# First scores in fp32, statistics copied between partition halves, and a later second z quarter in a chain of four layers

## The chip, the cores and the metric

One core of one Trainium2 chip. The metric is the device time of one execution in microseconds (us); the kernel is compiled once and its inputs lie in the device's memory.

## The reference

Input x is (8, 64, 16, 16), fp32. Four layers follow one another:

```
L0:  q, k (8 rows), v (32 rows) = W x + b;  a = softmax(q^T k);  x = gamma (Wo (v a^T) + bo) + x
L1:  the same with v of 64 rows and no output matrix:            x = x + v a^T
L2:  out = relu(batch_norm(x));  out = conv3x3(out, E0 sign(w0))
     out = relu(batch_norm(out)); x = conv3x3(out, E1 sign(w1)) + x      E = mean |w|
L3:  per 16 channel positions: mean and 4x4 covariance over all pixels of 4 quarters of the
     channels, Cholesky factor, triangular solve, then a 4x4 weight and a bias
```

The batch norms take mean and variance of a channel over all 8 images, so everything before them must be done first; the covariance is such a point too.

## The kernel before, in words

The 8 images are 4 pairs: partitions 0 to 63 hold the 64 channels of images 0 to 3, partitions 64 to 127 those of images 4 to 7, and a pair is 256 columns (a "quarter" of the 1024). The two attention layers make 8 turns (ITERS = 8; turn i is pair i % 4 of layer i // 4). The order of the work on each engine is written out by hand; semaphores join the engines.

An attention turn: TensorE projects (project, L602: an fp32 matmul of 128 weight columns gives queries and keys of both images in each of four blocks of 32 rows). VectorE evicts with the bias (first_parts, L917, to the tile cut). The value is split in three bf16 parts by two subtractions (later_parts: POOL L352, and for pair 0 VectorE L922). TensorE selects and repeats the parts (replicate, L612), VectorE casts them to bf16 (queries_keys, L931, tile qk). TensorE makes the scores (scores, L638) and their transpose (scores_t, L655). VectorE takes the maxima of rows (maxima, L902), ScalarE the exponentials' sums and their logarithm (totals, L468), POOL splits maxima and logarithms in parts (max_parts, ln_parts). TensorE turns them to rows (shifts_to_rows, L675), ScalarE evicts the rows (shift_rows, L493), TensorE adds them to the transposed scores (end of scores_t, L668), ScalarE exponentiates (exps, L484), TensorE multiplies with the values (mix, L685) and VectorE adds the shortcut (add_shortcut, L943). value_weights (TensorE L586, ScalarE L457) folds Wo and gamma into the values' weights and stands ahead of totals(0, 0) on ScalarE.

TensorE's order at the start is L717 to L734: fillers (keep_warm, matmuls whose result nobody reads), project(0), project(1), a filler, replicate(0), value_weights, scores(0), project(2), replicate(1), values(0), scores(1), project(3), fillers, shifts_to_rows(0), scores_t(0), replicate(2), values(1). Then the loop over 8 turns (L735 to L753): project(i+3), scores(i+2), shifts_to_rows(i+1), mix(i), values(i+2), replicate(i+3), scores_t(i+1). VectorE's loop is L983 to L1004; at i = 5 it also sums |w| of both convolutions (weight_sum, L897), at i = 6 it runs power_of_two(1) and mean_squares (L963; it reads TensorE's weight_means, L707).

Statistics: VectorE's bn_stats gives six numbers per partition and quarter (tile stats), for the first batch norm from L957 and L1007, for the second from L1032. TensorE's combine (L755) copies each half's six numbers to all partitions of the same channel by a matmul with 0/1 weights, in two parts: three quarters and the last one. bn_aggr (L1036) makes mean and variance. POOL raises the variance to the power -0.5 (L424) while VectorE makes z = (x - mean) * gain for two quarters (L1041). ScalarE writes the fp16 high parts of the convolution's input (L536, L541), VectorE the low parts (act L1015 or L1024, then L1026), TensorE convolves (L775): 9 taps of the high part, then 9 of the low part, a quarter's steps beginning 6 steps behind those of the quarter it is paired with.

Of the kernel before, what the change touches and what calls it, by code (L numbers as in the profile page):

```python
# [22 lines left out]
P = 128  # L23
B, C, H, W = 8, 64, 16, 16
G = 2
# [25 lines left out]
M2 = 2  # L51

WARM = (4, 8, 4, 1, 1, 13)
# [4 lines left out]
WARM_START = (6, 1, 2)  # L58
# [5 lines left out]
 P_BIAS3) = range(11)  # L64
P_W3 = 11
# [14 lines left out]
K_OWN = K_EPSN + Q * Q  # L80
K_COLS = K_OWN + G * P

# [5 lines left out]
def constants():  # L88
# [17 lines left out]
    for g in range(G):  # L106
        k[:, K_OWN + g * P:K_OWN + (g + 1) * P] = same_c * (part[:, None] // C == g)
# [17 lines left out]
def build(nc, x, attn_w, params, consts, select, conv_w, out):  # L125
    with ExitStack() as ctx:
# [19 lines left out]
        vt = sb("vt", [P, 2, CH, P])  # L146
        total = sb("total", [P, 2, G * CH])
# [5 lines left out]
        stats = [sb(f"stats{n}", [P, 6 * k]) for n, k in ((0, PAIRS), (1, PAIRS))]  # L153
# [60 lines left out]
        pb_mean = banks[4]  # L214
# [14 lines left out]
        rep_mm, qk_out = sem("rep_mm"), sem("qk_out")  # L229
        v_mm, v_out = sem("v_mm"), sem("v_out")  # L230
# [14 lines left out]
        comb_mm = sem("comb_mm")  # L245
# [44 lines left out]
        def proj(i):  # L290

            return (banks[7] if i in (1, 3) else pb_pv)[:, N:2 * N]
# [30 lines left out]
        def _(sp):  # L323
            sp.dma_start(xs[0][:, quarter(0)], x[:, quarter(0)]).then_inc(x_in[0], 16)
            sp.dma_start(prm[:], params).then_inc(prm_in, 16)
            sp.dma_start(xs[0][:, quarter(1)], x[:, quarter(1)]).then_inc(x_in[1], 16)
# [17 lines left out]
        def _(pool):  # L344
# [7 lines left out]
            def later_parts(i):  # L352

                pool.wait_ge(part0_out, i + 1)
                pool.wait_ge(part2_out, i)
                some = cut[PART_ROWS[1]:P, i]
                nc.gpsimd.tensor_tensor(some, some, tops(some), ALU.subtract).then_inc(part1_out, 1)  # L357
                pool.wait_ge(part1_out, i + 1)
# [28 lines left out]
            pool.wait_ge(part2_out, 2)  # L387
# [4 lines left out]
            pool.wait_ge(part2_out, 3)  # L392
# [4 lines left out]
            pool.wait_ge(part2_out, 4)  # L397
            max_parts(2)
            for i in range(1, ITERS - 1):
                if i == ITERS - 2:  # L400
# [5 lines left out]
                ln_parts(i + 1)  # L406
                pool.wait_ge(shift_out, i + 2)
                if PAIRS <= i + 3 < ITERS:
                    later_parts(i + 3)
                    pool.wait_ge(part2_out, i + 4)  # L410
                if i + 2 < ITERS:
                    max_parts(i + 2)
# [37 lines left out]
        def _(act):  # L450
            act.dma_start(aw[:, A_P0:A_V0], attn_w[:, A_P0:A_V0]).then_inc(p0_in, 16)
            act.dma_start(aw[:, A_V0:A_P1], attn_w[:, A_V0:A_P1]).then_inc(vo0_in, 16)
# [47 lines left out]

            value_weights()
# [80 lines left out]
        def _(pe):  # L582
# [19 lines left out]
            def project(i):  # L602
# [3 lines left out]
                if i >= 2:  # L606

                    pe.wait_ge(part0_out, i - 1 if i < PAIRS else i)
                w = A_P0 if i < PAIRS else A_P1
                mm(proj(i), aw[:, w:w + P], x_of(i), start=True, stop=True).then_inc(proj_mm, 1)  # L610

            def replicate(i):  # L612

                pe.wait_ge(part2_out, i + 1)
                if i == 0:
                    pe.wait_ge(half_in, 16)
                else:
                    pe.wait_ge(qk_out, i)
# [575 lines left out]
```

## Time and profile before

| | us |
|---|---|
| median of 2 runs | 70.45 (70.28 to 70.62) |
| the profiled execution | 69.08 |
| span of its instructions | 67.3 |
| TensorE / VectorE / ScalarE / POOL busy | 57.7 / 48.5 / 42.7 / 22.8 |

The profile is that of one execution. Its span goes from the first to the last instruction; the execution's time has 1.8 us more around it. PE is TensorE, PEld its weight loads, DVE VectorE, ACT ScalarE, POOL GpSimd. An fp32 matmul shows as two matmul instructions (passes). A matmul's duration contains its latency, so neighbouring matmuls overlap in the rows.

### The profile page before, as it was taken

How to read it: one execution, taken by the hardware profiler on the slowest of the kernel's cores; microseconds unless marked ns; L12 is line 12 of the kernel's file. 1: busy time of each engine (PE TensorE's matmuls, PEld its weight loads, DVE VectorE, ACT ScalarE, POOL GpSimd, SP SyncE). 2: the span in 40 equal slices, each digit the busy share in tenths (PEclk: the TensorE clock that was granted, in tenths of full speed). 3: DMA queues.
4: the chain of work that ended last, by engine and by line, in shares of the span. 5: the costliest groups of instructions: out<-in, count | busy, mean ns of one | idle time of the engine just before them, and what ended most of it. 6: DMA issues, size and time to landing. Idle time of an engine off the chain costs nothing.

```text
span 67.3 us, 1827 instructions
## 1 busy us (share of the span) xinstructions
PE 57.7 (86%) x645; PEld 35.1 (52%) x648; DVE 48.5 (72%) x131; ACT 42.7 (63%) x130; POOL 22.8 (34%) x69
## 2 busy tenths in 40 slices
PE   5997858779999999999899899899799999989700
PEld 2242533535373544655366457299676897943300
DVE  0029699789787979878699853799949997477430
ACT  0710398979999898989999493380018883266430
POOL 6100724783283736438243008700016000009100
PEclk9999999999999999999999999999999999999996
DMA  0987920000000000000000000000000000000035
GB/s 0 251 252 211 393 117 0 0 0 0 0 0 0 15 0 0 5 0 5 0 0 0 0 10 0 0 0 10 0 0 0 10 0 10 0 0 0 0 125 186
DMA packets 2168, 2.69 MB, mean 40 GB/s; under 512 B 368, under 2 KB 1520, under 8 KB 2160
## 3 DMA queue, kind: packets, MB, share of 16 engines
q1 hardware_dynamic: 1872, 2.39, 10.8%
q10 hardware_dynamic: 288, 0.20, 0.9%
q8 instruction: 5, 0.08, 0.5%
q14 instruction: 3, 0.02, 0.1%
HBM read 2.06 MB, written 0.52 MB: 38 GB/s over the span
## 4 chain that ended last, share of the span: by engine, by line
PE 42%; DVE 30%; ACT 10%; issue 9%; POOL 4%; POOLq 1%; DVEq 0%; ACTq 0%
PE bank L696 8%; PE bank L775 7%; DVE shift L910 6%; ACT bank L474 5%; PE bank L600 4%; DVE qk L934 4%; PE bank L610 4%; PE bank L758 3%; DVE cut L920 3%; PE bank L634 3%; PE bank L650 3%; ACT probs L490 2%; DVE wabs L900 2%; POOL rstd L424 2%; ACT conv_in L536 2%
## 5 line engine op out<-in xcount | busy, mean ns | idle before, releaser
L474 ACT ACTIVATE bank<-bank,shift 128x256 f32<-128x256 f32 x32 | 14.3, 447 | 1.9 <-DVE shift L910 1.8
L910 DVE TENSOR_REDUCE shift<-bank 128x2 f32<-128x512 f32 x16 | 10.4, 685 | 1.4 <-PE bank L650 1.3
L600 PE MATMUL bank<-const-bfloat16-1.0 128*128 128x512 bf16 x33 | 9.6, 425 | 0.9 <-PEq L1180 0.8
L775 PE MATMUL bank<-conv_in,taps 64*64 64x240 f16 (+2 forms) x288 | 9.2, 266 | 0.5 <-ACT conv_in L536 0.4
L696 PE MATMUL bank<-probs,vt 128*64 128x256 f32 x64 | 9.2, 389 | 0.3
L775 PEld LDWEIGHTS bank<-conv_in,taps 64*64 64x64 bf16 x288 | 8.4, 106 | 1.2 <-issue 0.8
L490 ACT ACTIVATE probs<-bank 128x512 f32<-128x512 f32 x16 | 8.6, 590 | 0.6 <-PE bank L671 0.5
L920 DVE TENSOR_SCALAR cut<-bank,prm 128x256 f32<-128x256 f32 x8 | 3.9, 481 | 6.2 <-PE bank L610 6.2
L357 POOL TENSOR_TENSOR cut<-cut 64x256 f32<-64x256 f32 x7 | 4.3, 613 | 7.5 <-DVE cut L920 5.0
L474 ACT ACTIVATION_READ_ACCUMULATOR bank<-bank,shift 128x1 f32 x32 | 6.5, 204 | 0.0
L696 PEld LDWEIGHTS bank<-probs,vt 128*64 128x64 f32 x64 | 5.1, 136 | 2.4 <-issue 1.3
L610 PE MATMUL bank<-x,aw 128*128 128x256 f32 x16 | 6.1, 467 | 0.1
L600 PEld LDWEIGHTS bank<-const-bfloat16-1.0 128*128 128x128 bf16 x36 | 3.8, 114 | 4.3 <-issue 1.8
L934 DVE CAST qk<-bank 128x512 bf16<-128x512 f32 x8 | 5.5, 684 | 0.2 <-PE bank L620 0.2
L650 PE MATMUL bank<-qk 64*128 64x256 bf16 x32 | 3.1, 274 | 1.6 <-DVE qk L934 1.6
L360 POOL TENSOR_TENSOR cut<-cut 32x256 f32<-32x256 f32 x7 | 4.3, 613 | 0.6
L610 PEld LDWEIGHTS bank<-x,aw 128*128 128x128 f32 x16 | 2.6, 206 | 3.3 <-issue 1.7
L940 DVE COPY vt<-bank 128x256 f32<-128x256 f32 x8 | 3.4, 420 | 0.8 <-PE bank L634 0.6
L1026 DVE SCALAR_TENSOR_TENSOR conv_in<-act,conv_in 128x256 f16<-128x256 f32 x8 | 3.4, 425 | 0.6 <-ACT conv_in L536 0.3
L378 POOL TENSOR_TENSOR shift<-shift 128x4 f32<-128x4 f32 x8 | 1.6, 203 | 6.2 <-ACT shift L481 5.5
L666 PE MATMUL bank<-qk 64*128 64x256 bf16 x32 | 3.1, 274 | 0.6 <-DVE cut L920 0.6
L498 ACT ACTIVATE shift_t<-bank 128x256 bf16<-128x256 f32 x8 | 3.1, 384 | 0.9 <-PE bank L682 0.8
(131 smaller groups left out, 95.4 us busy)
## 6 DMA issues: line engine op xcount, KB each, us to landing
cw<-conv_w SPq DMA_DIRECT2D x2, 288.0 KB, 3.7
x<-x_in SPq DMA_DIRECT2D x4, 128.0 KB, 2.8
out<-res SPq DMA_DIRECT2D x2, 256.0 KB, 2.2
kst<-consts SPq DMA_DIRECT2D x1, 428.0 KB, 4.6
aw<-attn_w ACTq DMA_DIRECT2D x1, 128.0 KB, 2.4
aw<-attn_w SPq DMA_DIRECT2D x1, 128.0 KB, 3.4
half<-select SPq DMA_DIRECT2D x1, 96.0 KB, 2.8
kst<-consts SPq DMA_DIRECT2D x1, 64.5 KB, 3.1
```

The costliest lines, as they stand in the source:

```text
L357: nc.gpsimd.tensor_tensor(some, some, tops(some), ALU.subtract).then_inc(part1_out, 1)
L360: nc.gpsimd.tensor_tensor(some, some, tops(some), ALU.subtract).then_inc(part2_out, 1)
L474: nc.scalar.activation(part, part, ACT.Exp, bias=shift[:, i % 2, t, g * C + MAX_ROW:g * C + MAX_ROW + 1], accum_out=total[:, i % 2, n:n + ...
L490: nc.scalar.activation(probs[:, i % 2, g], pb_t[g][:].rearrange("p (t n) -> p t n", t=CH), ACT.Exp).then_inc(exp_out, 1)
L600: mm(bank[:], filler, filled, start=True, stop=True)
L610: mm(proj(i), aw[:, w:w + P], x_of(i), start=True, stop=True).then_inc(proj_mm, 1)
L650: last = mm(pb_s[(2 * i + g) % 3][:, t * N:(t + 1) * N], qk[rows, i, 0, t * P:(t + 1) * P], qk[rows, i, 1, :], start=True, stop=True)
L696: last = mm(mixed(i)[g * C:(g + 1) * C], vt[:, i % 2, t, g * C:(g + 1) * C], probs[:, i % 2, g, t, :], start=(t == 0 and i < ITERS - 1), s ...
L775: last = mm(img(pb_conv[n][q][lanes(place), 0:N])[:, inside(-dy, H), inside(-dx, W)], taps[n][lanes(g), tap, :], conv_in[n][part][lanes(g) ...
L910: ve.tensor_reduce(shift[:, i % 2, :, g * C + MAX_ROW], pb_s[(2 * i + g) % 3][:].rearrange("p (t n) -> p t n", t=CH), AX.X, ALU.max, negat ...
L920: ve.tensor_scalar(cut[:, i], proj(i), prm[:, bias:bias + 1], None, ALU.add).then_inc(part0_out, 1)
L934: ve.tensor_copy(qk[:, i].rearrange("p o n -> p (o n)"), pb_rep[:]).then_inc(qk_out, 1)
```

## The change

Pair 0 of layer 0 no longer goes through parts and replicate. Two fp32 matmuls with 64 weight columns give queries and keys at the same partitions (rows 0 to 7 for one image, 32 to 39 for the other); VectorE evicts the queries, ScalarE the keys, and scores(0) and scores_t(0) are fp32 matmuls of 8 rows. Shifts are added in a function of their own (add_shifts). x's quarter 1 is loaded from ScalarE's queue. On TensorE two fillers of the start go, scores_t(0) and shifts_to_rows(0) stand ahead of project(3). The weights' |w| sums come one turn later, the weight means behind the last statistics; two fillers (LAST_WAIT) take their place. power_of_two is cut in two. combine is replaced by VectorE copies of half the partitions to the other half (other_lanes); bn_aggr reads them from SBUF. The second z quarter of the first batch norm waits for POOL's power. mean_squares and a copy of the last layer's weights move behind that. Filler counts around the second statistics go from 4 and 1 to 5 and 4.

```diff
-WARM = (4, 8, 4, 1, 1, 13)
+WARM = (4, 8, 5, 4, 1, 13)
-WARM_START = (6, 1, 2)
+WARM_START = 6
+LAST_WAIT = 2
...
@@ sync: the load of x's quarter 1 goes, scalar: it comes @@
             act.dma_start(aw[:, A_P0:A_V0], attn_w[:, A_P0:A_V0]).then_inc(p0_in, 16)
+            act.dma_start(xs[0][:, quarter(1)], x[:, quarter(1)]).then_inc(x_in[1], 16)
             act.dma_start(aw[:, A_V0:A_P1], attn_w[:, A_V0:A_P1]).then_inc(vo0_in, 16)
...
+            act.wait_ge(first_k_mm, 1)
+            nc.scalar.activation(first[:, 1], pb_rep[0:G * BLOCK, 0:N], ACT.Identity,
+                                 bias=prm[0:G * BLOCK, P_BK_FIRST:P_BK_FIRST + 1]).then_inc(first_k_out, 1)
             value_weights()
             totals(0, 0)
...
@@ tensor @@
+            def project_first():
+
+                wait_x(pe, 0)
+                pe.wait_ge(p0_in, 16)
+                for n, (bank, done) in enumerate(((proj(0), proj_mm), (pb_rep[:, 0:N], first_k_mm))):
+                    cols = n * G * CQ
+                    mm(bank[0:G * BLOCK], aw[:, A_P0 + cols:A_P0 + cols + G * BLOCK], x_of(0), start=True, stop=True).then_inc(done, 1)
...
+            def operands(i, g):
+
+                if i == 0:
+                    rows = slice(BLOCK * g, BLOCK * g + CQ)
+                    return first[rows, 0], first[rows, 1]
+                rows = slice(C * g, C * (g + 1))
+                return qk[rows, i, 0], qk[rows, i, 1]
...
             def scores(i):
 
-                pe.wait_ge(qk_out, i + 1)
+                if i == 0:
+                    pe.wait_ge(part0_out, 1)
+                    pe.wait_ge(first_k_out, 1)
+                else:
+                    pe.wait_ge(qk_out, i)
...
-            keep_warm(WARM_START[0], pb_t[0])
-
-            project(0)
+            keep_warm(WARM_START, pb_t[0])
+
+            project_first()
             project(1)
-            keep_warm(WARM_START[1], pb_t[0])
-            replicate(0)
+            scores(0)
             value_weights()
-            scores(0)
             project(2)
             replicate(1)
             values(0)
             scores(1)
+            scores_t(0)
+            shifts_to_rows(0)
             project(3)
-            keep_warm(WARM_START[2], pb_t[0])
-            shifts_to_rows(0)
-            scores_t(0)
+            add_shifts(0)
             replicate(2)
             values(1)
...
                 if i == ITERS - 2:
                     last_shortcut()
-                    weight_means()
+                    pe.wait_ge(total_out, 2 * CH * (ITERS - 1))
+                    keep_warm(LAST_WAIT, banks[4])
...
             pe.wait_ge(x_out, ITERS - 1)
-            pe.wait_ge(stats0_out, PAIRS - 1)
-            combine(0, range(PAIRS - 1))
+            pe.wait_ge(kst_in, 16)
             pe.wait_ge(last_stats, 1)
-            combine(0, range(PAIRS - 1, PAIRS))
+            weight_means()
             keep_warm(WARM[1])
...
             conv_steps(0, range(STEPS))
-            pe.wait_ge(eps1_set, 1)
-            pe.wait_ge(stats_out, PAIRS - 1)
-            combine(1, range(PAIRS - 1))
-            pe.wait_ge(stats_out, PAIRS)
-            combine(1, range(PAIRS - 1, PAIRS))
             pe.wait_ge(taps_out, 2)
...
-            pe.wait_ge(z0_out, 3)
+            pe.wait_ge(kst_in, 16)
...
@@ vector @@
+            power_of_two(0)
             first_parts(0)
-            later_parts(0)
             first_parts(1)
-            queries_keys(0)
+            by_power(0)
             maxima(0, 0)
...
-                if i == PAIRS + 1:
+                if i == ITERS - 2:
                     for n in range(2):
                         weight_sum(n)
...
                     power_of_two(1)
-                    ve.tensor_copy(tt[:, :, Q:2 * Q],
-                                   prm[:, P_W3:P_W3 + Q * Q].rearrange("p (i r) -> p i r", i=Q)).then_inc(w3_set, 1)
-                    mean_squares()
-
+                    by_power(1)
+
+            def other_lanes(n, some):
+
+                cols = slice(6 * some.start, 6 * some.stop)
+                there = slice(OWN + 6 * some.start, OWN + 6 * some.stop)
+                for g in range(G):
+                    last = ve.tensor_copy(stats[n][lanes(1 - g), there], stats[n][lanes(g), cols])
+                last.then_inc(swap_out, 1)
+
+            dve.wait_ge(stats0_out, PAIRS - 1)
+            other_lanes(0, range(PAIRS - 1))
             dve.wait_ge(pv_mm, ITERS)
...
             for n in range(2):
-                dve.wait_ge(comb_mm, n + 1)
-                ve.bn_aggr(mv[n][:], pb_small[:, 0:2 * 6 * PAIRS]).then_inc(var_out, 1)
+                dve.wait_ge(last_stats if n == 0 else stats_out, 1 if n == 0 else PAIRS)
+                other_lanes(n, range(PAIRS - 1, PAIRS))
+                dve.wait_ge(swap_out, 2 * n + 2)
+                ve.bn_aggr(mv[n][:], stats[n][:]).then_inc(var_out, 1)
...
                 for q in range(2):
+                    if n == 0 and q == 1:
+                        dve.wait_ge(rstd_out, 1)
...
                 inputs(n, 1)
                 if n == 0:
+                    mean_squares()
                     step(ve.tensor_scalar(esq[:], esq[:], E_SQUARE_MIN, None, ALU.max))
...
                     for q in range(1, PAIRS):
                         conv0_statistics(q)
+                        if q == PAIRS - 2:
+                            dve.wait_ge(stats_out, PAIRS - 1)
+                            dve.wait_ge(eps1_set, 1)
+                            other_lanes(1, range(PAIRS - 1))
+                    ve.tensor_copy(tt[:, :, Q:2 * Q],
+                                   prm[:, P_W3:P_W3 + Q * Q].rearrange("p (i r) -> p i r", i=Q)).then_inc(w3_set, 1)
```

POOL's order stays as it was, except that base is written at the end of turn 5's block and not at the head of turn 6's, and that later_parts' counts are one lower.

## Rows read from the trace of the kernel before

**Rows 1.** The page's part 1: busy us, share of the span, instructions.
```profile
PE 57.7 (86%) x645; PEld 35.1 (52%) x648; DVE 48.5 (72%) x131; ACT 42.7 (63%) x130; POOL 22.8 (34%) x69
```

**Rows 2.** Busy times by stretch: stretch, length, engines' busy us, clock, DMA share, GB/s.
```profile
0.00:4.00 4.00, 3.24 (x8) 1.23 (x8) 0.00 (x0) 1.58 (x2) 1.25 (x8) 1.00 0.50 135
...
22.00:28.00 6.00, 5.84 (x48) 3.34 (x48) 5.24 (x11) 5.53 (x21) 3.67 (x10) 1.00 0.02 4
...
43.00:50.00 7.00, 6.15 (x164) 5.41 (x163) 5.46 (x19) 2.08 (x4) 0.61 (x4) 1.00 0.01 2
```

**Rows 3.** Timeline, all engines, 4 to 14 us: start, us, engine, line, operation.
```profile
4.68 0.48 DVE L920 TENSOR_SCALAR cut<-bank,prm 128x256 f32<-128x256 f32 x1 [4.68 <-PE bank L610]
...
5.20 0.42 DVE L926 TENSOR_TENSOR cut<-cut 64x256 f32<-64x256 f32 x1
...
6.46 0.49 PE L590 MATMUL bank<-aw 64*128 64x128 f32 x2
...
6.86 0.61 POOL L357 TENSOR_TENSOR cut<-cut 64x256 f32<-64x256 f32 x1 [4.96 <-DVE cut L920]
7.11 0.37 ACT L462 ACTIVATE wv<-bank,prm 128x128 f32<-128x128 f32 x1 [3.36 <-PE bank L591]
...
7.32 0.39 PE L650 MATMUL bank<-qk 64*128 64x256 bf16 x4 [0.25 <-DVE qk L934]
...
7.82 1.29 DVE L910 TENSOR_REDUCE shift<-bank 128x2 f32<-128x512 f32 x2 [0.56 <-PE bank L650]
...
8.55 0.45 ACT L474 ACTIVATE bank<-bank,shift 128x256 f32<-128x256 f32 x1 [0.83 <-DVE shift L910]
...
9.03 0.68 DVE L934 CAST qk<-bank 128x512 bf16<-128x512 f32 x1
...
13.27 1.07 ACT L490 ACTIVATE probs<-bank 128x512 f32<-128x512 f32 x2
```

**Rows 4.** TensorE's timeline: fp32 matmuls, 128*128 or 128*64 weights.
```profile
3.37 1.19 PE L610 MATMUL bank<-x,aw 128*128 128x256 f32 x2
...
4.69 0.74 PE L610 MATMUL bank<-x,aw 128*128 128x256 f32 x2
...
14.67 1.09 PE L696 MATMUL bank<-probs,vt 128*64 128x256 f32 x8
```

**Rows 5.** Timeline of the loop's last turns, 34 to 38 us.
```profile
34.34 1.40 DVE L900 TENSOR_REDUCE wabs<-cw 128x1 f32<-128x576 f32 x2
...
37.13 0.27 PE L682 MATMUL bank<-half,shift 128*128 128x128 f16 x2 [0.28 <-DVE vt L940]
...
37.44 0.38 ACT L498 ACTIVATE shift_t<-bank 128x256 bf16<-128x256 f32 x1 [0.38 <-PE bank L682]
```

**Rows 6.** Timeline of the statistics, 40 to 51 us.
```profile
40.62 0.43 DVE L1007 BATCH_NORM_STATS2 stats<-bank 128x6 f32<-128x256 f32 x1 [0.26 <-PE bank L696]
...
41.85 0.38 DVE L1036 BATCH_NORM_AGGREGATE mv<-bank 128x2 f32<-128x48 f32 x1 [0.80 <-PE bank L758]
...
42.31 0.72 POOL L424 TENSOR_TENSOR rstd<-mv,kst 128x1 f32<-128x1 f32 x1 [0.56 <-DVE mv L1036]
...
50.18 0.56 POOL L424 TENSOR_TENSOR rstd<-mv,kst 128x1 f32<-128x1 f32 x1 [6.33 <-DVE mv L1036]
```

**Rows 7.** VectorE's timeline: small operations, and the second statistics, 38 to 50 us.
```profile
38.25 0.17 DVE L1002 COPY tt<-prm 128x16 f32<-128x16 f32 x1
38.33 0.15 DVE L966 COPY emean<-bank 128x2 f32<-128x2 f32 x1
...
38.52 0.16 DVE L967 TENSOR_TENSOR esq<-emean 128x1 f32<-128x1 f32 x1
...
47.09 0.15 DVE L1056 TENSOR_SCALAR nscale<-emean 128x1 f32<-128x1 f32 x1
47.16 0.14 DVE L1057 TENSOR_SCALAR nxm<-mv 128x1 f32<-128x1 f32 x1
...
49.72 0.38 DVE L1036 BATCH_NORM_AGGREGATE mv<-bank 128x2 f32<-128x48 f32 x1 [0.88 <-PE bank L758]
```

More of the change, by code:

```diff
@@ L63 @@
 (P_BQK0, P_BQK1, P_GAMMA, P_BO, P_BV0, P_BV1, P_BNG0, P_BNB0, P_BNG1, P_BNB1,
- P_BIAS3) = range(11)
-P_W3 = 11
+ P_BIAS3, P_BK_FIRST) = range(12)
+P_W3 = 12
 P_COLS = P_W3 + Q * Q
@@ L105, in constants @@
     k[:, K_MH] = -0.5
-    for g in range(G):
-        k[:, K_OWN + g * P:K_OWN + (g + 1) * P] = same_c * (part[:, None] // C == g)
     return k
@@ L146, in build @@
         vt = sb("vt", [P, 2, CH, P])
+        first = sb("first", [G * BLOCK, 2, N])
         total = sb("total", [P, 2, G * CH])
@@ L151, in build @@
         probs = sb("probs", [P, 2, G, CH, N])
-        stats = [sb(f"stats{n}", [P, 6 * k]) for n, k in ((0, PAIRS), (1, PAIRS))]
+        stats = [sb(f"stats{n}", [P, G * OWN]) for n in range(2)]
         mv = [sb(f"mv{n}", [P, 2]) for n in range(2)]
@@ L648, in scores @@
                     for g in range(G):
-                        rows = slice(C * g, C * (g + 1))
-                        last = mm(pb_s[(2 * i + g) % 3][:, t * N:(t + 1) * N], qk[rows, i, 0, t * P:(t + 1) * P],
-                                  qk[rows, i, 1, :], start=True, stop=True)
+                        queries, keys = operands(i, g)
+                        last = mm(pb_s[(2 * i + g) % 3][:, t * N:(t + 1) * N], queries[:, t * P:(t + 1) * P],
+                                  keys, start=True, stop=True)
                         if t == CH - 1:
@@ L664, in scores_t, with add_shifts @@
                     for g in range(G):
-                        rows = slice(C * g, C * (g + 1))
-                        mm(pb_t[g][:, t * N:(t + 1) * N], qk[rows, i, 1, t * P:(t + 1) * P],
-                           qk[rows, i, 0, :], start=(t == 0), stop=False, skip_group_check=True)
+                        queries, keys = operands(i, g)
+                        mm(pb_t[g][:, t * N:(t + 1) * N], keys[:, t * P:(t + 1) * P],
+                           queries, start=(t == 0), stop=False, skip_group_check=True)
+            def add_shifts(i):
+                if i == 0:
+                    pe.wait_ge(ones16_set, 1 + G)
                 pe.wait_ge(rows_out, i + 1)
@@ L753, in _ @@
                     scores_t(i + 1)
-            def combine(n, some):
-                for g in range(G):
-                    last = mm(pb_small[:, (PAIRS * g + some.start) * 6:(PAIRS * g + some.stop) * 6],
-                              kst[:, K_OWN + g * P:K_OWN + (g + 1) * P],
-                              stats[n][:, some.start * 6:some.stop * 6], start=True, stop=True)
-                if some.stop == PAIRS:
-                    last.then_inc(comb_mm, 1)
+                    add_shifts(i + 1)
             def conv_step(n, q, part, k):
@@ L980, in _ @@
             first_parts(3)
-            power_of_two(0)
             queries_keys(2)
@@ L1153, in projection @@
             rows = slice(g * C, (g + 1) * C)
-            out[rows, :, 0, g] = wq.T[:, None, :]
-            out[rows, :, 1, g] = wk.T[:, None, :]
+            for block in range(P // BLOCK):
+                place = 1 - g if block == 1 else g
+                out[rows, block, 0, place] = wq.T
+                out[rows, block, 1, place] = wk.T
         return out.reshape(P, P)
```

75 lines of the change are left out of this document (39 added, 36 removed).

## The prediction

> **What bounds the kernel now.** I read the page's busy shares first, then the busy times by stage, then the timeline of the stretches that the change touches. TensorE is busy for 86% of the span [rows 1]. The stages say what that means: in the attention loop (22 to 28 us) TensorE is busy for 5.84 of 6.00 us, with ScalarE at 5.53 and VectorE at 5.24 [rows 2]. The loop is one ring of waits in which all three are nearly full, one turn of 3.75 us, so whatever starts it earlier moves all that follows, and nothing in the change shortens a turn. In the first convolution (43 to 50 us) TensorE has 6.15 and VectorE 5.46 of 7.00 us [rows 2]; there VectorE writes the low parts of the inputs and then the statistics. The time to win or lose is therefore at three places: the start, before the ring is full; the loop's last turn; and the two statistics stages, where a chain of small steps runs alone.
>
> I work in the profiled execution (69.08 us, of which 67.3 is span). The runs' median is 70.45, so a difference found there is taken off 70.45.
>
> **The start.** Before: project(0) runs at 3.37 to 4.56, VectorE evicts (4.68, 0.48), splits twice (5.20, 0.42, and the same again), TensorE replicates, VectorE casts, and the scores start at 7.32, the maxima at 7.82, ScalarE's exponentials at 8.55 [rows 3, 4]. The change drops both splits, the replicate and the cast of pair 0 (0.42 + 0.42 + 0.40 + 0.68 us on the path) and puts fp32 matmuls in.
>
> Step 1, two fp32 matmuls with 64 weight columns. An fp32 matmul is two passes. With 128 weight columns two passes over 256 columns take 0.74 us at 4.69; less about 0.3 of load and tail that is 0.22 a pass. With 64 columns eight passes take 1.09, some 0.11 each [rows 4]. At 3.37 TensorE is at the lower of its two clock levels (1.2 of 2.4 GHz): the same two passes need 1.19 [rows 4], 0.43 each, though the granted clock of 0 to 4 us is given as 1.00 [rows 2]. So I take 0.21 a pass with 64 columns: queries done at about 4.10, keys at 4.55. VectorE has the queries at 4.65 (0.48 as in row 4.68), ScalarE the keys at 5.0 (0.4, as for its 128x256 read at 37.44) [rows 3, 5]. The x quarter 1 goes out 0.48 us earlier, from ScalarE's queue, so project(1) need not wait: about 4.55 to 5.15. The value weights' load then goes out 0.45 later, and so does ScalarE's table load; both are wanted only after 4.5.
>
> Step 2, scores(0) in fp32: eight passes instead of four bf16 matmuls. Lower end 0.44 us, as those four take now (0.39 at 7.32, and the step to the next) [rows 3]; upper end 2.06, eight passes of 0.22 in a line and 0.3 of load and tail. I take 1.35: the two images lie in different row strips, so a pass of one can run beside a pass of the other, but matmuls start in order, which leaves five passes of 0.22 and 0.27. This is nearest to the 128-column rows. So scores(0) runs 5.15 to 6.5, the first image's done at 6.3.
>
> Step 3, what is late next. VectorE could reduce the first maxima from 6.35 on, against 7.82. But ScalarE has value_weights in front of its exponentials, and TensorE's part of that stands behind the scores: 6.35 to 6.95 (0.6, as from 6.46 to ScalarE's start at 7.11), then ScalarE's two reads 0.6 (0.37 for the first) [rows 3]. Exponentials start at 7.6 against 8.55: **0.95 won**. On the other side, POOL's two splits for pair 1 take 1.3 from 6.86 now [rows 3]; its input comes at 5.75 instead of 6.59, so they end at 7.3; project(2) and replicate(1) follow value_weights on TensorE at 6.95 to 7.8; the cast runs at 7.85 against 9.03 [rows 3]: 1.18 won. Behind that, scores_t(0), also 1.35, now stands ahead of shifts_to_rows(0), at 8.95 to 10.3, when POOL's parts of the logarithm are ready anyway, and project(3) goes behind both: its eviction is wanted only after the last maxima of pair 1 (10.65). The idle 0.2 us of ScalarE at 10.7 goes. The second half of ScalarE's string then ends at about 13.2 where exps(0) ends at 14.33 now, and mix(0), which starts at 14.67 [rows 3, 4], at about 13.45. I take **1.2 us** for the start. The bounds: scores fully side by side, 1.6; all passes in a line, twice, 0. power_of_two(0) leaves 12.1 to 13.1, where VectorE waits anyway, for the wait on the first matmul; its second half (0.4) fits between the evictions and 6.35, and would cost itself if the maxima came sooner.
>
> **The loop's last turn.** VectorE sums the weights at 34.34 for 1.40 us [rows 5], ahead of add_shortcut(5) and values_out(7), and TensorE's shifts_to_rows(7) waits for the latter until 37.13. The change puts the sums behind values_out(7). Next late is ScalarE: exps(6) keeps it busy until 37.06, and it is idle for 0.38 before shift_rows(7) at 37.44 [rows 5], so that can win 0.38 at most. Two fillers now stand in front of shifts_to_rows(7) (the weight means stood there): they end near 36.8, the rows near 37.1. **0.3 won.** base stays between the same POOL operations. mean_squares and the copy of the last weights leave idle time of VectorE, so their absence wins nothing here.
>
> **First statistics.** Out: TensorE's combine. The last bn_stats ends at 41.05, bn_aggr starts at 41.85 [rows 6]: 0.80 between. In: two copies of half the partitions, 0.17 each as the small copy at 38.25 [rows 7]. Whether two overlap decides: two small independent operations start 0.07 apart at 47.09 [rows 7], so a pair costs between 0.24 and 0.34. I take 0.34, a copy behind the other, since no row shows an overlap of two that read and write different halves of the partitions. The first pair (quarters 0 to 2) comes between stats(2) and the last bn_stats and delays that by 0.17. Sum: 0.17 + 0.05 + 0.34 + 0.05 until bn_aggr against 0.80, so 0.2 won. Then z: POOL's power takes 0.72 beside VectorE's two z operations from SBUF, but 0.56 where they read PSUM [rows 6]; with the second z behind it I take 0.56: 0.16 won. Weight means and eight fillers on TensorE end with the first inputs, at no cost.
>
> The Trainium skill has a rule that speaks against these copies: "VectorE: DVE Perf Modes", section "Two Vector instructions with no wait between them", says that an instruction whose first input or output starts in another group of 32 partitions than that of the one before waits for all earlier ones to finish. By it each copy stands alone, the sum taken here; by the 0.07 of the row at 47.09, the rival with overlapping copies. No row here shows it.
>
> **First convolution.** VectorE is its bound: its statistics end at 48.84 (bn_aggr at 49.72 after 0.88 idle [rows 7]). Added: the second z behind the power delays the first low part by about 0.1 (ScalarE's high part hides the rest); mean_squares, two dependent steps 0.19 apart (38.33, 38.52), 0.39 [rows 7]; a pair of copies 0.34. Taken away: from the last statistics to bn_aggr it is 0.88; now 0.08 for the weights' copy, 0.34 and 0.05, so 0.41 won. Net **0.42 lost**. TensorE's longer fillers (9 instead of 5) end about 2.9 us after the convolution, before the inputs of the second one (about 3.1), so they cost nothing.
>
> **Sum.** 1.2 + 0.3 + 0.2 + 0.16 - 0.42 = 1.44 us. Profiled 69.08 - 1.44 = 67.6; median 70.45 - 1.44 = **69.0 us**.
>
> **Rivals.**
> Copies overlap: 0.10 more in each of four pairs, 0.4 in all: 68.6. For it: the 0.07 at 47.09; against: those two lie in the same partitions.
> Scores fully side by side: start 1.6: 68.6. For it: the bf16 scores do so now; against: two passes per matmul, started in order.
> Fp32 passes in a line: scores(0) ends at 7.2, value_weights and replicate(1) at 7.7 and 8.5, scores_t(0) 0.7 later too: the start wins nothing, 70.45 - 0.24 = 70.2.
> The ring doesn't take the early start (a load, or POOL's splits, hold pair 2): again 70.2. Against: POOL's splits have 0.5 us to spare.
> Slower: TensorE stays at its lower level through the start, since the small matmuls and the wait for ScalarE's keys stand where project(1) ran at 0.74 after project(0)'s 1.19 [rows 4]. Then scores(0) takes 2.5, value_weights 1.0, project(2) 1.19: replicate(1) ends near 10.7 instead of 8.6, 2.1 late: 70.45 + 2.1 - 0.24 = 72.3. It decides if scores(0) still runs at 0.43 a pass. Against: TensorE has less idle time from 4 to 7 us than now, where it went up.
>
> **How the numbers follow.** Two per cent (1.41 us, below 69.04) is about what a measurement of this kernel tells from no change. Forecast 0.45, half of it on either side of that line (0.23 faster, 0.22 within); copies overlap 0.17 and scores side by side 0.09, both faster; passes in a line 0.12 and no early ring 0.08, both within; lower clock 0.09, slower. Faster 0.49, same 0.42, slower 0.09. Both small wins together give 70.45 - 2.24 = 68.2, so the range goes from 68.1 to 70.4, which leaves out the clock case and some of the tails.
>
> **What would show it.** Right: exponentials start near 7.6, mix(0) near 13.5, turns of 3.75 us after it; shift_rows(7) 0.3 earlier against mix(0)'s turn; bn_aggr 0.6 behind the last bn_stats; POOL's first power at 0.56; from that power to the second bn_aggr's end 7.5 us where it is 7.07. Wrong: fp32 score passes at 0.43; a turn longer than 3.75; a second convolution that waits for fillers instead of its inputs.

## The result and the profile after

The change makes the kernel slower: its median is 70.22 us (11 runs, 70.03 to 71.73) against 69.91 for the kernel before on the same chip (10 runs, 68.67 to 70.62); the ratio, after over before, is 1.019 [1.015, 1.024]. Some executions of either kernel take over a microsecond longer than its others (five of the ten of before, 70.28 and more; two of the eleven after, 71.46 and more), and all ratios here leave those out; so a ratio above 1 stands beside medians that nearly agree. The forecast was faster, by 1.44 us.

The profiled execution took 70.03 us (before: 69.08). I cut both spans at four starts on TensorE: the first mix, the last mix but one, mix(6), the first and the second convolution.

| stretch, us | before | after | difference | forecast |
|---|---|---|---|---|
| start, to mix(0) | 14.67 | 13.52 | -1.15 | -1.2 |
| loop, mix(0) to mix(6) | 23.53 | 23.16 | -0.37 | -0.3 |
| first statistics, mix(6) to the first convolution | 5.66 | 8.08 | +2.42 | -0.36 |
| first convolution to the second | 7.56 | 7.48 | -0.08 | +0.42 |
| the rest | 15.88 | 15.86 | -0.02 | 0 |

One stretch loses 2.42 us. All the others together win 1.62, where 1.08 was forecast for them. The starts at which I cut, on TensorE's timeline, first before and then after:

```profile
38.20 2.38 PE L696 MATMUL bank<-probs,vt 128*64 128x256 f32 x16
...
43.86 4.37 PE L775 MATMUL bank<-conv_in,taps 64*64 64x256 f16 x144 [0.38 <-ACT conv_in L536]
51.42 1.55 PE L775 MATMUL bank<-conv_in,taps 64*64 64x256 f16 x40
```

```profile
52.24 1.55 PE L797 MATMUL bank<-conv_in,taps 64*64 64x256 f16 x40 [0.69 <-ACT conv_in L542]
```

The other three starts of after stand in the rows below: 13.52, 36.68 and 44.76.

The page after, span, part 1 and the clock's line of part 2 (beside [rows 1]):

```profile
span 68.1 us, 1824 instructions
PE 58.8 (86%) x640; PEld 35.0 (51%) x643; DVE 49.9 (73%) x136; ACT 43.0 (63%) x131; POOL 22.7 (33%) x69
PEclk9999999999999999999999996589999999999999
```

TensorE is busy for 1.1 us more than before with five matmuls fewer: the dip in the clock's line, about 41 to 45 us, is where.

The timeline after, the start (beside [rows 3, 4]):

```profile
3.46 1.17 PE L624 MATMUL bank<-x,aw 128*64 128x256 f32 x4
...
5.34 1.13 PE L677 MATMUL bank<-first 8*128 8x256 f32 x8
...
7.54 0.45 ACT L477 ACTIVATE bank<-bank,shift 128x256 f32<-128x256 f32 x1
...
13.52 1.09 PE L728 MATMUL bank<-probs,vt 128*64 128x256 f32 x8
```

The eight fp32 score passes take 1.13 us (forecast 1.35), ScalarE's exponentials start at 7.54 (7.6), mix(0) at 13.52 (13.45).

The timeline after, the first statistics, all engines (beside [rows 6]); the four single rows of POOL and VectorE come from narrower views of the same timeline:

```profile
36.68 2.38 PE L728 MATMUL bank<-probs,vt 128*64 128x256 f32 x16
38.75 0.75 POOL L421 TENSOR_SCALAR taps<-sign,bn_t 128x576 bf16<-128x576 f32 x1 [3.27 <-ACT sign L524]
38.88 0.66 DVE L1024 COPY stats<-stats 64x18 f32<-64x18 f32 x1
39.48 0.75 POOL L421 TENSOR_SCALAR taps<-sign,bn_t 128x576 bf16<-128x576 f32 x1
39.55 0.71 DVE L1024 COPY stats<-stats 64x18 f32<-64x18 f32 x1
40.16 0.42 DVE L1030 BATCH_NORM_STATS2 stats<-bank 128x6 f32<-128x256 f32 x1
40.71 0.34 DVE L1024 COPY stats<-stats 64x6 f32<-64x6 f32 x2
40.83 0.60 PE L743 MATMUL bank<-wabs,kst 128*128 128x1 f32 x4 [1.78 <-DVE stats L1030]
41.09 0.37 DVE L1061 BATCH_NORM_AGGREGATE mv<-stats 128x2 f32<-128x48 f32 x1
41.30 3.54 PE L606 MATMUL bank<-const-bfloat16-1.0 128*128 128x512 bf16 x8
41.55 0.57 POOL L426 TENSOR_TENSOR rstd<-mv,kst 128x1 f32<-128x1 f32 x1 [1.32 <-DVE mv L1061]
42.20 1.09 ACT L542 ACTIVATE conv_in<-z,bn_t,rstd 128x256 f16<-128x256 f32 x2 [1.20 <-POOL rstd L426]
44.76 0.96 PE L797 MATMUL bank<-conv_in,taps 64*64 64x256 f16 x22
```

Two losses stand here, one behind the other. The first pair of copies, each 64 partitions by 18 numbers, takes 0.66 and 0.71 us, while the second pair takes 0.34 for both. Each long copy ends just behind one of POOL's two operations on the convolutions' taps (39.54 behind 39.50, 40.26 behind 40.23). mix(7) is done at 39.06, but the last bn_stats, queued behind the copies, begins at 40.16, and TensorE, waiting for it, is idle for 1.78 us. Then the eight fillers take 3.54 us instead of some 1.9. The first convolution's first input is there at about 42.8 (ScalarE, 42.20 and half of 1.09); the convolution starts at 44.76, when the fillers are through.

The busy times by stretch after, with TensorE's granted clock behind the five engines (beside [rows 2]):

```profile
40.00:41.00 1.00, 0.17 (x2) 0.20 (x2) 0.85 (x4) 0.38 (x1) 0.23 (x1) 1.00 0.00 0
41.00:42.00 1.00, 1.00 (x6) 0.56 (x6) 0.85 (x3) 0.00 (x0) 0.45 (x1) 0.62 0.00 0
42.00:43.00 1.00, 1.00 (x4) 0.34 (x3) 0.74 (x2) 0.80 (x2) 0.69 (x4) 0.50 0.00 0
...
44.00:45.00 1.00, 1.00 (x8) 0.24 (x6) 0.89 (x5) 0.28 (x1) 0.00 (x0) 0.67 0.00 0
```

The granted clock falls to 0.50, the lower level (1.2 of 2.4 GHz), shortly after 41 us and is back shortly before 45. Ahead of the fall TensorE had stood idle for 1.78 us and run the four one-column matmuls of the weight means. The fall does not come in every execution: over the whole of the profiled one the mean granted clock is 0.975, but three of the ten others have 0.997 to 0.999. They took 70.06 to 70.22 us, no less; no trace of them was kept, so it stays open what they lost instead.

What the two losses come to is seen at the second convolution. From mix(6) to it the kernel before takes 13.22 us and the changed one 15.56. The first part, mix(6) to bn_aggr, grows from 3.65 to 4.41 us, the second, bn_aggr to the second convolution, from 9.57 to 11.15.

### The profile page after: what moved, and what is told of

It reads as the page before. It is cut to its first block, busy times and chain, and to the rows that moved or that the text cites. A ratio compares the mean times of both kernels' runs of the same rounds, so it can differ in the third digit from the quotient of the medians.

```text
span 68.1 us, 1824 instructions
## 1 busy us (share of the span) xinstructions
PE 58.8 (86%) x640; PEld 35.0 (51%) x643; DVE 49.9 (73%) x136; ACT 43.0 (63%) x131; POOL 22.7 (33%) x69
## 4 chain that ended last, share of the span: by engine, by line
PE 48%; ACT 21%; DVE 16%; issue 7%; POOL 3%; POOLq 1%; DVEq 0%
ACT bank L477 13%; PE bank L797 13%; PE bank L606 9%; PE bank L728 5%; ACT probs L493 4%; PE bank L616 4%; DVE shift L930 3%; DVE stats L1024 3%; PE bank L677 2%; PE bank L649 2%; PE bank L703 2%; PE bank L624 2%; PE bank L828 2%; PE bank L693 2%; PE bank L820 2%
## 5 line engine op out<-in xcount | busy, mean ns | idle before, releaser
L606 PE MATMUL bank<-const-bfloat16-1.0 128*128 128x512 bf16 x36 | 11.7, 475 | 0.9 <-PEq L1217 0.8
L797 PE MATMUL bank<-conv_in,taps 64*64 64x225 f16 (+2 forms) x288 | 9.1, 266 | 0.7 <-ACT conv_in L542 0.7
L606 PEld LDWEIGHTS bank<-const-bfloat16-1.0 128*128 128x128 bf16 x39 | 4.4, 122 | 5.5 <-issue 3.5
L945 DVE TENSOR_SCALAR cut<-bank,prm 128x256 f32<-128x256 f32 x7 | 3.4, 482 | 2.5 <-PE bank L616 2.5
L950 DVE CAST qk<-bank 128x512 bf16<-128x512 f32 x7 | 4.8, 685 | 0.5 <-PE bank L635 0.5
L616 PE MATMUL bank<-x,aw 128*128 128x256 f32 x14 | 4.9, 429 | 0.0
L426 POOL TENSOR_TENSOR rstd<-mv,kst 128x1 f32<-128x1 f32 x2 | 1.1, 560 | 9.4 <-DVE mv L1061 9.4
L677 PE MATMUL bank<-qk 64*128 64x256 bf16 x28 | 2.7, 274 | 1.0 <-DVE qk L950 1.0
L542 ACT ACTIVATE conv_in<-z,bn_t,rstd 128x256 f16<-128x256 f32 x3 | 1.7, 595 | 3.0 <-POOL rstd L426 3.0
```

Source lines behind the costliest of these rows:

```text
L606: mm(bank[:], filler, filled, start=True, stop=True)
L677: last = mm(pb_s[(2 * i + g) % 3][:, t * N:(t + 1) * N], queries[:, t * P:(t + 1) * P], keys, start=True, stop=True)
L797: last = mm(img(pb_conv[n][q][lanes(place), 0:N])[:, inside(-dy, H), inside(-dx, W)], taps[n][lanes(g), tap, :], conv_in[n][part][lanes(g) ...
L945: ve.tensor_scalar(cut[:, i], proj(i), prm[:, bias:bias + 1], None, ALU.add).then_inc(part0_out, 1)
L950: ve.tensor_copy(qk[:, i].rearrange("p o n -> p (o n)"), pb_rep[:]).then_inc(qk_out, 1)
```

## The experiments

The theory: POOL's taps hold something that VectorE's copies need, so the copies wait (some 1 us), and the gap that this opens on TensorE brings its clock down (some 1.8 us). The rivals: that the copies are slow by their shape, that fillers are too many, or that another part of the change (mean_squares, the late z, the new start) loses the time.

**The same copies by another operation.**

```diff
-                    last = ve.tensor_copy(stats[n][lanes(1 - g), there], stats[n][lanes(g), cols])
+                    last = ve.tensor_reduce(stats[n][lanes(1 - g), there],
+                                            stats[n][lanes(g), cols].unsqueeze(2), AX.X, ALU.max)
```

A maximum over an axis of length one moves the same numbers between the same partitions.

> The changed kernel with all eight half copies written as reductions over an axis of length one, nothing else. Port theory: the first pair waits because POOL's two taps operations (0.75 us each) hold a path to SBUF that VectorE's fp32 copy also wants; a reduction does not want it, so the first pair takes 0.35 instead of 1.38 us, TensorE waits about 0.5 instead of 1.8 us and its eight fillers take 1.7 instead of 3.4: span near 65.3 against 68.1. Rival, the crossing of partition halves is slow the first time: the pair stays near 1.4 and the span near 68.

The timeline of this kernel, the first statistics:

```profile
39.29 1.47 POOL L421 TENSOR_SCALAR taps<-sign,bn_t 128x576 bf16<-128x576 f32 x2 [3.27 <-ACT sign L524]
39.41 0.35 DVE L1024 TENSOR_REDUCE stats<-stats 64x18 f32<-64x18 f32 x2
...
40.35 0.58 PE L743 MATMUL bank<-wabs,kst 128*128 128x1 f32 x4 [0.76 <-DVE stats L1031]
...
42.62 4.72 PE L797 MATMUL bank<-conv_in,taps 64*64 64x256 f16 x144
50.69 1.55 PE L797 MATMUL bank<-conv_in,taps 64*64 64x256 f16 x40 [0.88 <-ACT conv_in L542]
```

Beside the same 1.47 us of POOL the pair takes 0.35 instead of 1.38. Shape, partitions and place are the same, so it is the copy operation beside POOL that waits. TensorE is idle for 0.76 instead of 1.78, and the first statistics take 5.41 us instead of 8.08. The span is 66.6 and missed the 65.3 that was expected: the start came 0.54 later (mix(0) at 14.06), and from the first convolution to the second it takes 8.07 us, the cost of the moved work, no longer hidden. The profiled run took 68.47 us; the median, 69.62 (4 runs; before 69.0 there), shows no gain: the other three runs had a mean clock of 0.967 to 0.970, and no trace of them was kept.

Up to the second convolution it takes 13.48 us instead of 15.56. The copies' wait is the first 1.04 of the 2.08 (mix(6) at 37.21 to bn_aggr at 40.58 is 3.37 instead of 4.41). The other 1.04 lies behind bn_aggr (10.11 instead of 11.15), where slow fillers hold the convolution up no more.

**Fillers in the gap.** Before the wait for the last statistics TensorE gets eight fillers, behind the weight means two instead of eight.

```diff
+            keep_warm(8)
             pe.wait_ge(last_stats, 1)
             weight_means()
-            keep_warm(WARM[1])
+            keep_warm(2)
```

> The changed kernel with eight fillers ahead of TensorE's wait for the last statistics and two instead of eight behind it; the copies stay as they are. Clock theory: of the loss of some 3 us behind the loop about 1.9 is TensorE at half its clock after 1.8 us without work, so the first convolution starts at the first inputs (42.9) and not at 44.8: span near 66.2; the copies still take 1.38. Rival, all of the loss is the late statistics: span stays within 0.3 of 68.1.

The timeline, and then a row of the busy times by stretch, at the start:

```profile
40.42 1.37 DVE L1025 COPY stats<-stats 64x18 f32<-64x18 f32 x2
40.53 1.92 PE L606 MATMUL bank<-const-bfloat16-1.0 128*128 128x512 bf16 x8
...
44.47 1.76 PE L797 MATMUL bank<-conv_in,taps 64*64 64x256 f16 x50 [1.22 <-ACT conv_in L542]
```

```profile
12.00:13.00 1.00, 1.00 (x5) 0.50 (x6) 0.37 (x1) 0.97 (x6) 0.73 (x3) 0.50 0.00 0
```

The copies still take 1.37 us, but eight fillers take 1.92, and the convolution waits for ScalarE's input, as it should. The first statistics take 6.25 us: the clock's part of the loss at the convolution's start is 8.08 - 6.25 = 1.83. What stays above the 5.41 of the reductions, 0.84, is the copies' part there. Some of the 1.83 is lost again: this convolution takes 8.29 us, where the changed kernel's takes 7.48, since VectorE has not gone ahead of it here; up to the second convolution it is 14.54 against 15.56, a gain of 1.02. The span (68.6) and the median (70.52, 4 runs) missed the expectation: here mix(0) came at 14.88, with a clock of 0.50 from 12 us on, which this edit, 25 us later, doesn't touch.

**No fillers behind the weight means.**

```diff
             weight_means()
-            keep_warm(WARM[1])
```

> The changed kernel without the eight fillers behind the weight means; the copies still take 1.38 us. Clock theory: the fillers, at half clock, hold the first convolution until 44.8 though its inputs are there at 42.9; without them it starts 6.2 us behind mix(6) instead of 8.08, but at half clock, so that the stretch to the second convolution grows from 7.5 by up to 2. If the fillers cost nothing: 8.08 stays.

The busy times by stretch of this kernel, at the first convolution:

```profile
41.00:42.00 1.00, 0.41 (x4) 0.32 (x3) 0.82 (x3) 0.00 (x0) 0.47 (x1) 0.63 0.00 0
42.00:43.00 1.00, 0.07 (x2) 0.10 (x4) 0.76 (x2) 0.82 (x2) 0.67 (x4) 0.50 0.00 0
...
47.00:48.00 1.00, 1.00 (x27) 0.98 (x20) 0.47 (x2) 0.00 (x0) 0.00 (x0) 0.50 0.00 0
```

The clock falls at the same place, so the fillers don't cause the fall. Without them the first statistics end as early as in the run before (6.26), but the convolution starts at the lower level and stays there for some 5 us: 9.97 us instead of 7.48. The span is 68.8 and the median 72.5 (4 runs). With the fillers the clock is back shortly before 45 us, without them at about 48; up to the second convolution that costs 0.67 (16.23 against 15.56). The changed kernel itself, run again beside it, gave 70.06 us and the same stretches within 0.05 (8.09 and 7.48).

> The changed kernel once more. mix(0) at 13.5 or, if TensorE's clock rises after its first matmuls instead of with them, at 14.1; the first pair of copies at 1.38 us in either case, and 7 to 8.1 us from mix(6) to the first convolution.

**The copies alone, in the kernel before.** Its combine is taken out, the copies put in, nothing else is changed.

```diff
-                dve.wait_ge(comb_mm, n + 1)
-                ve.bn_aggr(mv[n][:], pb_small[:, 0:2 * 6 * PAIRS]).then_inc(var_out, 1)
+                other_lanes(n, range(PAIRS - 1, PAIRS))
+                dve.wait_ge(swap_out, 2 * n + 2)
+                ve.bn_aggr(mv[n][:], stats[n][:]).then_inc(var_out, 1)
```

> The kernel before with TensorE's exchange replaced by VectorE's copies, nothing else. Port theory: the first pair falls on POOL's taps (40.3 to 41.75) and ends near 41.7 instead of 40.8, the last bn_stats 1.1 late, TensorE idle for 1.5 us and then slow: span 69.0 to 70.0 against 67.3. Rival, the start edits cause the loss: span within 0.5 of 67.3.

The timeline of this kernel:

```profile
40.43 1.37 DVE L995 COPY stats<-stats 64x18 f32<-64x18 f32 x2
...
42.48 1.69 PE L601 MATMUL bank<-const-bfloat16-1.0 128*128 128x512 bf16 x7 [1.88 <-DVE stats L1001]
```

The ratio is 1.013 [1.004, 1.022]: the copies alone make the kernel before slower. The first statistics grow by 0.75 us (6.41), not by 2.42, since the clock stays at 1.00 here. TensorE's gap is even longer (1.88 against 1.78), but fillers follow it at once; in the changed kernel the weight means follow it, which this kernel has run earlier. The expectation had TensorE slow behind its gap and a span of 69.0 to 70.0; the clock didn't fall, and the span is 68.0. The first convolution takes 7.49 against 7.56 before: there the copies win 0.07, with POOL idle.

**The weight means ahead of the wait, the copies kept.** That tells whether the gap alone brings the clock down.

```diff
-            pe.wait_ge(last_stats, 1)
             weight_means()
+            pe.wait_ge(last_stats, 1)
```

> The changed kernel with its tensor_copy, only the weight means ahead of TensorE's wait for the last statistics, so that the fillers stand right behind the gap, as in the kernel before with the copies alone (clock 1.00 there behind 1.88 us of idle time). If the clock falls because the weight means stand between gap and fillers: copies still 1.38, TensorE idle some 1.2 us (the weight means take 0.6 of the gap), eight fillers 1.9, clock 1.00, the first statistics 6.1 to 6.3 us instead of 8.08, the first convolution about 8.0, span about 66.8. If any such gap brings the clock down: fillers 3 us or more and 7.5 to 8.1 us of statistics.

The timeline of this kernel, the first statistics, and its rows by stretch:

```profile
40.12 1.38 DVE L1024 COPY stats<-stats 64x18 f32<-64x18 f32 x2
40.23 0.61 PE L743 MATMUL bank<-wabs,kst 128*128 128x1 f32 x4
...
41.88 1.92 PE L606 MATMUL bank<-const-bfloat16-1.0 128*128 128x512 bf16 x8 [1.04 <-DVE stats L1030]
...
44.19 4.92 PE L797 MATMUL bank<-conv_in,taps 64*64 64x256 f16 x144 [0.38 <-ACT conv_in L542]
52.48 1.55 PE L797 MATMUL bank<-conv_in,taps 64*64 64x256 f16 x40 [0.91 <-ACT conv_in L542]
```

```profile
41.00:42.00 1.00, 0.12 (x1) 0.12 (x2) 0.87 (x3) 0.14 (x1) 0.47 (x1) 1.00 0.00 0
42.00:43.00 1.00, 1.00 (x6) 0.41 (x5) 0.92 (x4) 0.25 (x1) 0.20 (x1) 1.00 0.00 0
```

The copies take 1.38 us as in the changed kernel, the clock stays at 1.00, the fillers take 1.92, and the first statistics 6.26 us, as expected. The order on TensorE is worth 1.8 us at the first convolution's start and 1.0 at the second's (14.55 against 15.56), as the first convolution takes 8.29 us here. This run's gap is also shorter (1.04), so by itself it doesn't tell length from what follows; the copies alone, with 1.88 of gap and no fall, speak for what follows. That is not proven: the fall stands in the three traces with the weight means behind the long gap and in none of the others at this place, but each other order has one trace, and three executions of the changed kernel have no such fall in their mean clock. The span is 68.4, where 66.8 was expected, and the median 70.58 (4 runs; before 69.17): mix(0) came at 14.75, with the first projection at 1.94 us where the changed kernel's took 1.17.

**Combine put back, all the rest kept.** TensorE's combine returns in place of the copies, with the filler counts of before.

```diff
-                other_lanes(n, range(PAIRS - 1, PAIRS))
-                dve.wait_ge(swap_out, 2 * n + 2)
-                ve.bn_aggr(mv[n][:], stats[n][:]).then_inc(var_out, 1)
+                dve.wait_ge(comb_mm, n + 1)
+                ve.bn_aggr(mv[n][:], pb_small[:, 0:2 * 6 * PAIRS]).then_inc(var_out, 1)
```

> The changed kernel with the exchange of statistics by TensorE as before, and the filler counts 4 and 1; start, last turn and the late second z stay. If these three win what their rows say (mix(0) 1.15 earlier, the last turn 0.37, the power 0.16) and only the 0.39 of the moved mean squares is lost: span near 66.1, against 67.3 of the kernel before. If the early start is lost later: near 67.3.

Its first statistics:

```profile
39.08 0.43 DVE L1040 BATCH_NORM_STATS2 stats<-bank 128x6 f32<-128x256 f32 x1 [0.25 <-PE bank L731]
...
40.31 0.38 DVE L1069 BATCH_NORM_AGGREGATE mv<-bank 128x2 f32<-128x48 f32 x1 [0.80 <-PE bank L792]
40.48 1.91 PE L609 MATMUL bank<-const-bfloat16-1.0 128*128 128x512 bf16 x8
```

The span is 66.2, as expected: without the copies the change wins 1.1 us of span in this run. The ratio is 0.990 [0.986, 0.995], but on three of its nine runs; the median of the nine is 69.13, and 69.0 before. Start (13.52) and loop (23.14) are those of the changed kernel; the first statistics are back at 5.65, the first convolution takes 8.02, 0.46 more than before.

**The late z, with reductions as copies.** VectorE's wait for POOL's power is taken out.

```diff
-                    if n == 0 and q == 1:
-                        dve.wait_ge(rstd_out, 1)
```

> Half copies as reductions, and the second z quarter again ahead of POOL's power. If the two z operations hold POOL back: the power takes 0.72 instead of 0.56 and the first convolution starts 0.16 later, 5.57 us behind mix(6); VectorE's first low part comes no later, so the stretch to the second convolution is about 0.1 shorter. If not: 5.41 and no change.

The ratio is 0.986 [0.979, 0.992], on two of its four runs (median 68.7; before 69.15). The first statistics take 5.42 us with the early z and 5.41 with the late one: the power takes 0.72 again, as expected, but the 0.16 that POOL wins with the late z is not seen, since the fillers end last there in both.

**A version without the losses.** Reductions as copies; the weight means ahead of TensorE's wait; the mean squares and the copy of the last weights on ScalarE instead of VectorE.

```diff
-            pe.wait_ge(last_stats, 1)
             weight_means()
+            pe.wait_ge(last_stats, 1)
             keep_warm(WARM[1])
...
+            act.wait_ge(e_mm, 1)
+            nc.scalar.activation(emean[:], pb_mean[:, 0:2], ACT.Identity).then_inc(esq_out, 1)
...
+            act.wait_ge(esq_out, 1)
+            nc.scalar.activation(esq[:], emean[:, 0:1], ACT.Identity, scale=emean[:, 0:1]).then_inc(esq_out, 1)
...
-                    mean_squares()
+                    dve.wait_ge(esq_out, 2)
```

> Half copies as reductions (as in the first of these runs), the weight means ahead of TensorE's wait for the last statistics, and the mean squares and the copy of the last weights on ScalarE, which is idle while POOL raises the variance. Measured so far with the reductions alone: 5.41 us from mix(6) to the first convolution, 8.07 from there to the second one (7.56 in the kernel before). If the 0.5 is VectorE's chain, of which mean squares are 0.39 and the weights' copy 0.08: near 7.6 and a span 0.45 below that of the reductions alone, 66.1 with a late rise of TensorE's clock at the start, 65.5 with an early one. If it is the copies: 8.0 stays.

Its first statistics:

```profile
39.39 0.61 PE L749 MATMUL bank<-wabs,kst 128*128 128x1 f32 x4
40.02 1.92 PE L612 MATMUL bank<-const-bfloat16-1.0 128*128 128x512 bf16 x8
...
42.24 1.52 PE L803 MATMUL bank<-conv_in,taps 64*64 64x256 f16 x41 [0.31 <-ACT conv_in L548]
```

Median 67.97 us (6 runs), ratio 0.981 [0.977, 0.985]: faster than both kernels. The fillers end before the first input now (0.31 of waiting), the first statistics take 5.16 us, and the convolution 7.72 instead of 8.07. Most likely that is the mean squares, which VectorE has no more; several edits stand together here, so it isn't shown by itself. Up to the second convolution it is 12.88 us, 0.34 less than in the kernel before.

**The same with the early z.** The wait for the power is taken out of that version (the diff of the late z).

> The best kernel so far with the second z quarter again ahead of POOL's power. With the reductions alone the fillers covered the power's 0.16; here the first convolution waits for its inputs. If the late z is worth its 0.16: 5.3 us instead of 5.16 from mix(6) to the first convolution. If not: 5.16.

Its power, with both z operations beside it, and the first convolution's start:

```profile
41.52 0.73 DVE L1067 TENSOR_SCALAR z<-x,mv,bn_t 128x256 f32<-128x256 f32 x2
41.56 0.72 POOL L426 TENSOR_TENSOR rstd<-mv,kst 128x1 f32<-128x1 f32 x1 [0.28 <-DVE mv L1062]
...
43.06 1.34 PE L803 MATMUL bank<-conv_in,taps 64*64 64x256 f16 x36 [0.47 <-ACT conv_in L548]
```

The power takes 0.72 again and the convolution starts 0.16 later (5.32 against 5.16), but it is 0.26 shorter (7.46 against 7.72), as VectorE comes to the low parts sooner. From mix(6) to the second convolution that is 12.78 us with the early z and 12.88 with the late one. The ratios, 0.987 [0.982, 0.993] and 0.981 [0.977, 0.985], overlap, and this profile's longer span (66.4 against 65.8) is its start (mix(0) at 14.56 against 13.93): no gain of the late z is shown.

**Two fillers at the start.** In the faster version, between values(0) and scores(1).

```diff
             values(0)
+            keep_warm(2)
             scores(1)
```

> The best kernel so far with two fillers in TensorE's wait ahead of scores(1), where it idles some 0.4 us. Runs with a granted clock near 0.97 lose 1.2 us, in the run with early fillers at 12 to 15 us. If the idle stretches of the start cause that: no run below 0.99 among six, and a median 0.3 to 0.5 lower. If not: the same share of runs at 0.97 as before (two of six).

Six of six runs lie between 67.82 and 68.29, with a mean clock of 1.00 in each; without these fillers two of six ran at 0.972 and 0.986 (69.22 and 68.81). In the version with the early z, run on the same chip, five of ten were at 0.973 to 0.975. The median stays (67.99; ratio 0.985 [0.981, 0.988]), where 0.3 to 0.5 less was expected. Six runs are too few to show that the fillers keep the clock up.

## Why the prediction was wrong

**The start: right.** 1.2 was forecast, 1.15 came: scores(0) at 1.13 for 1.35, exponentials at 7.54, and the ring took the early start. All passes in a line is out. Side by side is out only at its price, 0.44 for eight passes: with the prediction's own 0.22 a pass and 0.27, four passes in a row make 1.15, so the two images' passes most likely did run beside each other (an estimate; the forecast had five). The clock rival as it stood is out too, since the score passes took 1.13 in every trace, but a smaller one is left: in the eleven profiles with the new start, mix(0) comes between 13.51 and 13.57 in four, between 13.93 and 14.06 in three and between 14.56 and 14.88 in four, with the first projection at 1.17 to 1.22, 1.63 to 1.77 and 1.89 to 1.97 us; so against the 14.67 of before's one trace the new start lies between 0.21 us lost and 1.15 won, and the profiled run of the changed kernel was one of the best: there is some luck in the 1.15. The price of the latest four is 1.04 to 1.36, not 2.1. **The loop's last turn: right** (0.3, measured 0.37).

**The first statistics: wrong, and this is the step that failed.** The prediction priced "a copy behind the other" at 0.34 a pair from a small copy at a time when POOL did nothing [rows 7], and let the first pair delay the last bn_stats by 0.17. That price holds for three pairs of four, each with POOL idle (0.34 at 40.71 and at 50.17, 0.35 at 49.24), so the copies didn't overlap either. The pair at 49.24 has the shape of the first:

```profile
49.24 0.35 DVE L1024 COPY stats<-stats 64x18 f32<-64x18 f32 x2
```

The first pair, the only one beside POOL, took 1.38: 1.04 more, of which the runs show 0.84 at the first convolution's start (6.25 against 5.41) and all 1.04 at bn_aggr (4.41 us behind mix(6) against 3.37). At the price of 0.34 the sum would have held: 3.37 against the 3.65 of before is 0.28 won, 0.2 forecast. I looked only at the instruction's own engine, not at what another did in the same microsecond. The Trainium skill has the rule: "SBUF — State Buffer", section "Who interferes with whom", says that VectorE's copy, when its operands allow its two-port mode, contends with GpSimd for one shared pair of ports, which the first to issue holds for its whole instruction while the other fully blocks, and that tensor_reduce on this chip never does. By it each copy waits for one taps operation; the traces agree, with 1.38 for the copies and 0.35 for the reductions beside the same 1.47 us of POOL.

**"Weight means and eight fillers on TensorE end with the first inputs, at no cost": wrong by 1.83 us at the first convolution, and by 1.02 at the second.** The gap that the copies left opened the way; that the weight means right behind it brought the clock down is what the traces suggest (6.25 and 6.26 where fillers come first). The step was half right without the long copies (0.76 of idle time, clock at 1.00, fillers 0.25 too late: 5.41 against 5.16). With the wait of 1.78 and the weight means behind it the clock fell, and the same fillers took 3.54 us. The prediction had its clock rival at the start alone; for 41 us it named no wait of TensorE at all.

**z behind the power: the size was right, the sign of its use not shown.** POOL took 0.56 for 0.72. The fillers hid it in the kernels with weight means behind the wait, and in the faster version the low parts give it back.

**The first convolution: mechanism right, hidden in the result.** 0.42 was forecast. In the changed kernel the stretch is 0.08 shorter, since the fillers held its start while VectorE had gone ahead with the inputs. With the fillers at full clock it is 0.46 (combine back) to 0.51 us (reductions) longer, and 0.73 where they hold the start no more (8.29); the copies' part, 0.34 - 0.41 = -0.07, came out as -0.07. The faster version, with the mean squares on ScalarE, gets 0.35 back, which fits. The second convolution waits for its inputs, not for fillers, as forecast.

The sum: forecast -1.44 of span, measured +0.80. Of the 2.24 between them the first statistics are 2.78, and 0.50 of the first convolution and 0.04 of the rest go the other way. A second fault stands in the base: two runs of before with a median of 70.45 were the forecast's level, while ten have 69.91 and the profiled execution had 69.08, from which the forecast would have been 67.6. That the measured 70.22 lies between the stated 68.1 and 70.4 is luck of this base: from 69.91 the same range would have ended at 69.9.

## What to carry to other kernels

When a small operation moves to VectorE, look at POOL's row for the same microsecond before taking its duration from another place: here copies of 18 numbers took 0.7 us each because they ran beside POOL, and a tensor_reduce over an axis of length one did the same move in 0.17. A delay on one engine is to be followed to TensorE's gap and to what comes right after it: the first statistics grew by 0.75 us with fillers right behind the gap and by 2.42 with the four small matmuls of the weight means in between (one order in one trace, the other in two). Count a loss at the next point where the engines meet as well: of the 1.83 us of slow fillers 1.02 were left at the second convolution. Work that has no reader soon, such as the weight means, is better tried ahead of a wait than behind it.

## What was not expected of the hardware

The same start runs at different speeds: the four fp32 passes of the first projection took 1.17 us in the changed kernel's profile, 1.63 in the faster version's, 1.89 in that with fillers in the gap and 1.94 in that with the weight means ahead, and mix(0) followed at 13.52, 13.93, 14.88 and 14.75. The granted clock reads 1.00 from 3 to 8 us in all of these, so the record doesn't show what differs, and that TensorE is at its lower level at 3.37 us, as the prediction took it, rests on durations alone. Fall and recovery of the clock at 41 to 45 us, in contrast, came again in the second traced run of the same kernel, with both stretches within 0.02 us, though not in every execution. And slow fillers paid: at the lower level they held the convolution up by 1.82 us (8.08 against 6.26), but without them it took 2.49 longer (9.97 against 7.48).
